# Two layers on eight cores: a guard for large scores, values and sums of the second attention in one matmul, folding and LayerNorm in one stage

## The diff under test

1. A guard. From the projected queries and keys of each attention, VectorE takes the largest absolute value of blocks of 32 and squares them; TensorE sums them by head and VectorE turns them into a bound on the scores. The result, 128 where the bound holds on every partition, is read by TensorE and VectorE when the attention starts. If it is below 128, another path first computes every row's maximum and takes it off the scores; otherwise the attention runs as before. TensorE has both paths in its program and branches.
2. In the second attention the values of each head lie beside 32 columns of ones, so one matmul of 64 columns gives values and sums; two heads fill one bank, and two banks hold the four heads. The sums then lie on other partitions than the values and are copied over.
3. Folding and LayerNorm of the second layer are one stage, with the LayerNorm's first steps ahead of the folding.

```diff
+class Bound:
+    def take(self, v, n, pair):
+        v.reduce_max(self.tops[:, 16 * n:16 * n + 32].rearrange("p (t a) -> p t a", t=2),
+                     pair.rearrange("p t (a b) -> p t a b", b=32), axis=AX.X, apply_absolute_value=True).then_inc(self.top, 1)
+        if n == self.n - 2:
+            v.wait_ge(self.top, self.n // 2)
+            v.tensor_mul(self.tops[:, :], self.tops[:, :], self.tops[:, :]).then_inc(self.squared, 1)
+    def norms_pe(self, pe):
+        pe.wait_ge(self.squared, 1)
+        n = 8 * self.n
+        for b in range(2):
+            pe.matmul(self.k.bank(6 + b, n), self.k.blocks[:, :], self.tops[:, b * n:b * n + n]).then_inc(self.mm, 1)
+    def norms_dve(self, v):
+        v.wait_ge(self.mm, 2)
+        for b in range(2):
+            v.reduce_max(self.norm[:, b:b + 1], self.k.bank(6 + b, 8 * self.n), axis=AX.X).then_inc(self.read, 1)
...
+    def count_pe(self, pe):
+        pe.wait_ge(self.read, 4)
+        pe.matmul(self.k.bank(6, 1), self.k.onesb[:, :], self.held[:, :]).then_inc(self.mm, 1)
+    def count_dve(self, v):
+        v.wait_ge(self.mm, 3)
+        v.tensor_copy(self.k.safe[:, self.which:self.which + 1], self.k.bank(6, 1)).then_inc(self.read, 1)
...
 first_projections: VectorE's loop over n (96 outputs, VectorE reads the even ones)
+                a = n - n_pair
+                if 0 <= a < n_qk:
+                    vec.wait_ge(evv, a // 2 + 1)
+                    vec.wait_ge(eva, a // 2 + 1)
+                    bound.take(vec, a, pair(a))
+                if n == n_norm:
+                    bound.norms_dve(vec)
+                elif n == n_count:
+                    bound.count_dve(vec)
...
-                    s.activation(ab[:, :], staged(a), AF.Abs, accum_out=k.absum[:, i:i + 1]).then_inc(suma, 1)
+                    s.activation(k.psum[:, 2048:3072], staged(a), AF.Abs, accum_out=k.absum[:, i:i + 1]).then_inc(suma, 1)
...
 both attentions, TensorE
+            safe = pe.value_load(k.safe[0:1, 0:1])
...
+            def usual(here):
+                run(range(ng - 8))
+                ahead = here()
+                run(range(ng - 8, ng + lag))
+                return ahead
+            def other():
+                all_scores()
+                run(range(ng + lag), True)
+            either(k, pe, safe > 127, usual, other)
+            with pe.If(safe < 0):
+                pe.drain()
...
 both attentions, VectorE
+            with vec.If(vec.value_load(k.safe[0:1, 0:1]) < 128):
+                for c in range(H * KC):
...
 fold_and_layernorm: the order on TensorE (turn, fold) and VectorE (steps, fold)
+        for n in range(turned["x", 10]):
+            turn(n)
+        for i in range(14):
+            steps(i)
+        for n in range(16 * 3):
+            fold(n)
+            if n in (7, 15, 23):
+                steps(14 + n // 8)
+            if n in (15, 23):
+                turn(turned["x", 11 + n // 16] - 1)
+            if n == 31:
+                steps(17)
+                steps(18)
+                for t in (13, 14, 15):
+                    turn(turned["x", t] - 1)
...
+                q.dma_start(out=xi[:, b * D:(b + 1) * D], in_=x_tm[tc * 128:(tc + 1) * 128, :]).then_inc(ld[b], 16)
...
 low_rank_projections
+        def _(g):
+            g.memset(zv[:, :], 1.0).then_inc(one, 1)
+            bound.smaller_blocks(g, blk)
...
-                    vec.tensor_copy(target(n), k.bank(n % 4)).then_inc(evv, 1)
+                    vec.wait_ge(one, 1)
+                    for b in range(2):
+                        c = vec.tensor_copy(*by_token(n, b))
+                    c.then_inc(evv, 1)
+                a = n - 4
+                if 0 <= a < n_fm:
+                    vec.wait_ge(evv, a // 2 + 1)
+                    vec.wait_ge(eva, a // 2 + 1)
+                    bound.take(vec, a, (zq, zk)[a // 16][:, a % 16 * 512:a % 16 * 512 + 1024].rearrange("p (t n) -> p t n", t=2))
...
 attention_and_routing: values and finish
-                    if i >= 1 and part[0][0][1:] == (0, 0):
-                        pe.wait_ge(cp, 2 * i)
-                    for bank, ones in ((5, False), (6, True)):
-                        for (i_, j, kc), o in part:
-                            lhs = k.onesb[:, 0:w] if ones else zv[:, kc * 512 + (g * P + j) * w:kc * 512 + (g * P + j) * w + w]
-                            m = pe.matmul(k.bank(bank)[j * w:j * w + w, :], lhs,
-                                          p[:, (n % nr) * 1536 + o:(n % nr) * 1536 + o + 512],
-                                          start=kc == 0, stop=kc == KC - 1)
+                    for (i_, j, kc), o in part:
+                        if i >= 1 and kc == 0 and j % 2 == 0:
+                            pe.wait_ge(cp, 2 * i - (j == 0))
+                        m = pe.matmul(k.bank(5 + j // 2)[j % 2 * HD:j % 2 * HD + HD, :],
+                                      zv[:, kc * 1024 + (g * P + j) * HD:kc * 1024 + (g * P + j) * HD + HD],
+                                      p[:, (n % nr) * 1536 + o:(n % nr) * 1536 + o + 512], start=kc == 0, stop=kc == KC - 1)
...
-                v.reciprocal(inv[:, :], raw[:, 512:1024]).then_inc(rc, 1)
-                v.wait_ge(rc, 2 * i + 1)
+                mine = [(r, raw[r:r + R, b * 512:b * 512 + 512]) for r, b in ((0, 0), (64, 0), (32, 1), (96, 1))]
+                for r, b in ((0, 0), (64, 0), (32, 1), (96, 1)):
+                    other = r + (-R if b else R)
+                    v.tensor_copy(inv[r:r + R, :], raw[other:other + R, b * 512:b * 512 + 512]).then_inc(rc, 1)
+                v.wait_ge(rc, 9 * i + 4)
+                v.reciprocal(inv[:, :], inv[:, :]).then_inc(rc, 1)
+                v.wait_ge(rc, 9 * i + 5)
                 o = (qi % 2) * 2048 + g * 512
-                v.tensor_mul(y[:, o:o + 512], raw[:, 0:512], inv[:, :]).then_inc(rc, 1)
+                for r, values in mine:
+                    v.tensor_mul(y[r:r + R, o:o + 512], values, inv[r:r + R, :]).then_inc(rc, 1)
```

More of the change, by code:

```diff
@@ L21 @@
 NZERO = 16
+FAR = -1e30
+SAFE = 64.0
 class Prog:
@@ L100, in _ @@
             g.memset(k.ustrictb[:, :], 1.0).then_inc(made, 1)
-            g.wait_ge(made, 4)
+            g.memset(k.far[:, :], FAR).then_inc(made, 1)
+            g.memset(k.blocks[:, :], 0.0).then_inc(made, 1)
+            g.wait_ge(made, 6)
+            for i in range(2):
+                g.memset(k.blocks[i * HD:i * HD + HD, i * HD:i * HD + HD], 1.0).then_inc(made, 1)
+                g.wait_ge(made, 7 + i)
+            for sign in (1, -1):
+                g.affine_select(out=k.far[:, :], in_=k.far[:, :], compare_op=ALU.is_ge, fill=0.0,
+                                base=0, pattern=[[sign, 128]], channel_multiplier=-sign).then_inc(made, 1)
+                g.wait_ge(made, 9 if sign == 1 else 10)
             g.affine_select(out=k.ident[:, :], in_=k.ident[:, :], compare_op=ALU.not_equal, fill=1.0,
@@ L204, in first_projections, with either @@
+def either(k, eng, cond, usual, other):
+    nc = k.nc
+    k.nbuf += 1
+    label = lambda part: f"either{k.nbuf}_{part}"
+    eng.br_cond(cond, label("usual"), label("other"))
+    nc.enter_bb(label("usual"))
+    ahead = usual(eng.mark_branch_hint_location)
+    eng.br(label("end")).branch_hint(ahead)
+    nc.enter_bb(label("other"))
+    other()
+    eng.br(label("end"))
+    nc.enter_bb(label("end"))
 def first_projections(k, x_tm, wqkv, xln, q, kk, v, w1, w2):
     nc = k.nc
-    *ind, mm, eva, evv, suma, sumv, sts, agg, sqr, rsd, nrm, tr, ev = k.sems(
+    *ind, mm, eva, evv, suma, sumv, sts, agg, sqr, rsd, nrm, tr, ev, tpd, sqd, bmm, brd = k.sems(
@@ L462, in values, with run @@
                 m.then_inc(av, 1)
[L464 to L468, removed]
+            def run(ns, exact=False):
+                for n in ns:
+                    if n < ng:
+                        scores(n, exact)
+                    if n in due:
+                        values(due[n])
+            def usual(here):
[9 more added lines that the diff above has]
+                pe.drain()
         @block.scalar
@@ L481, in _ @@
             tri = k.stair[:, 384:512]
+            with vec.If(vec.value_load(k.safe[0:1, 0:1]) < 128):
+                for c in range(H * KC):
+                    vec.wait_ge(found, c + 1)
+                    vec.reduce_max(top[:, c:c + 1], k.psum[:, c % 2 * 2048:c % 2 * 2048 + c % KC * 128 + 128],
+                                   axis=AX.X).then_inc(seen, 1)
+                vec.wait_ge(seen, H * KC)
+                vec.tensor_scalar_mul(top[:, :], top[:, :], -1.0).then_inc(seen, 1)
             def mask(n):
@@ L838, in _, with fold_and_layernorm, order @@
             order(evacuate, gelu, lambda n: None)
-def fold_low_rank(k, W, wqz, wkz, wvz, woz, bqk, bvz, bo, spare):
+PLACE = (0, 2, 1, 3)
+def fold_and_layernorm(k, W, x_tm, xln, wqz, wkz, wvz, woz, bqk, bvz, bo, wo, wot, raw, nb=6):
     nc = k.nc
     lw, lo, lv, lb = k.fold_landed
```

(117 more changed lines are left out.)

253 lines of the change are left out of this document (132 added, 121 removed).

## The computation

```python
# layer 0: causal attention, 16 heads of 64
att = jnp.einsum('bhqd,bhkd->bhqk', q, k) * D_HEAD ** -0.5
att = att + (1.0 - tril)[None, None] * -1e9
w = jax.nn.softmax(att, axis=-1)
y = jnp.einsum('bhqk,bhkd->bhqd', w, v)
...
# layer 1: attention without a mask, 16 heads of 64 brought down to rank 32
zq, zk, zv = q @ V, k @ V, v @ V
att = jnp.einsum('bhqr,bhkr->bhqk', zq, zk) / jnp.sqrt(32)
att = jax.nn.softmax(att, axis=-1)
y_r = jnp.einsum('bhqk,bhkr->bhqr', att, zv)
y = (y_r @ U.T).transpose(0, 2, 1, 3).reshape(B, T, D)
return y @ Wo.T + bo
...
x = x + attention0(layernorm(x)); x = x + ffn0(layernorm(x))
x = x + attention1(layernorm(x)); x = x + experts(layernorm(x))
```

## The kernel as it stood

| | |
|---|---|
| median of 3 runs | 4003.42 us (4001.99 to 4008.2) |
| the profiled execution | 4023.69 us |
| its span, slowest core (core 4) | 4022.1 us (cores: 3878.0 to 4022.1) |
| TensorE matmul busy | 3274.8 us, 81% |
| VectorE busy | 1102.9 us, 27% |
| ScalarE busy | 1318.5 us, 33% |
| GpSimd busy | 255.0 us, 6% |

### Its profile

How to read it: one execution, slowest core, us unless ns; L and a number is a source line. 1 busy time by engine, 2 the same in 40 slices (tenths; PEclk the granted TensorE clock), 3 DMA queues, 4 the chain that set the end, 5 groups by cost and what they waited for, 6 DMA issues and landing times. The chain is left out here.

```text
span 4022.1 us, 50766 instructions; the slowest of 8 cores (3878.0 to 4022.1 us)
## 1 busy us (share of the span) xinstructions
PE 3274.8 (81%) x19108; PEld 1550.8 (39%) x19284; DVE 1102.9 (27%) x1685; ACT 1318.5 (33%) x1505; POOL 255.0 (6%) x295
## 2 busy tenths in 40 slices
PE   6988886799974987888858888789999988899830
PEld 3433333444432412221224354446645644344520
DVE  4456647621006213242331111112201111121104
ACT  2477834432102297778622011111111202111000
POOL 0000000000000000000001011100000011000103
PEclk9998898999985998778769998889999999999965
DMA  7893047511128098111119799994456879944697
GB/s 175 269 280 114 1 141 230 178 68 61 42 59 142 5 173 293 37 43 43 43 42 168 110 163 165 166 144 63 63 89 106 126 116 167 143 69 70 95 132 253
DMA packets 327387, 487.32 MB, mean 121 GB/s; under 512 B 27392, under 2 KB 233216, under 8 KB 327040
## 3 DMA queue, kind: packets, MB, share of 16 engines
q0 software_dynamic: 216624, 234.93, 39.6%
q1 hardware_dynamic: 110416, 247.80, 19.0%
HBM read 582.32 MB, written 118.49 MB: 174 GB/s over the span
## 5 line engine op out<-in xcount | busy, mean ns | idle before, releaser
L1532 PE MATMUL ps<-ex_xT,m_ring 128*128 128x384 bf16 (+2 forms) x6112 | 1033.7, 333 | 123.8 <-issue 59.8
L1532 PEld LDWEIGHTS ps<-ex_xT,m_ring 128*128 128x128 bf16 x6144 | 594.7, 101 | 563.2 <-issue 157.7
L1575 PE MATMUL ps<-m_ring,ex_h 128*128 128x512 bf16 x2252 | 510.9, 388 | 57.2 <-DMA m_ring<-L_ffn_w_down 32.3
L1208 ACT ACTIVATE ar_p<-ps 128x1536 bf16<-128x1536 f32 (+1 forms) x410 | 480.2, 1272 | 125.8 <-PE ps L1123 121.3
L1648 DVE TENSOR_TENSOR ex_h<-ps,ex_h 128x384 bf16<-128x384 f32 (+3 forms) x384 | 214.0, 558 | 975.2 <-ACT ex_h L1617 975.0
L1617 ACT ACTIVATE ex_h<-ps 128x384 bf16<-128x384 f32 (+3 forms) x384 | 188.3, 491 | 824.3 <-PE ps L1532 823.9
L1575 PEld LDWEIGHTS ps<-m_ring,ex_h 128*128 128x128 bf16 x2304 | 228.7, 100 | 336.8 <-issue 79.0
L476 ACT ACTIVATE at_p<-ps 128x1536 bf16<-128x1536 f32 (+3 forms) x200 | 253.3, 1331 | 68.9 <-PE ps L442 67.1
L1123 PE MATMUL ps<-b_zq,b_zk 32*128 32x512 bf16 x1024 | 185.5, 438 | 65.9 <-ACT ar_p L1208 63.1
L787 PE MATMUL ps<-f_xln,f_w1t 128*128 128x512 bf16 x995 | 228.8, 384 | 9.4 <-ACT f_h L832 6.0
L801 PE MATMUL ps<-f_w2t,f_h 128*128 128x512 bf16 x1002 | 226.6, 382 | 1.5 <-issue 0.5
(11 more groups left out here) (221 smaller groups left out, 2558.0 us busy)
## 6 DMA issues: line engine op xcount, KB each, us to landing
m_ring<-L_ffn_w_gate POOLq DMA_DIRECT2D x64, 1024.0 KB, 28.8
m_ring<-L_ffn_w_up POOLq DMA_DIRECT2D x64, 1024.0 KB, 35.8
m_ring<-L_ffn_w_down POOLq DMA_DIRECT2D x64, 1024.0 KB, 29.8
fp_in<-L_ffn_W SPq DMA_DIRECT2D x64, 512.0 KB, 5.8
xg<-at_zrow SPq DMA_DIRECT2D x16, 2048.0 KB, 23.7
f_in<-L_ffn_W SPq DMA_DIRECT2D x64, 512.0 KB, 4.8
ye<-ar_zrow SPq DMA_DIRECT2D x16, 2048.0 KB, 20.3
ex_xs<-xg SPq DMA_DIRECT2D x11, 1024.0 KB, 14.0
```

The costliest lines, as they stand in the source:

```text
L1208: s.activation(p[:, (n % nr) * 1536:(n % nr) * 1536 + width[n]], k.psum[:, start(n):start(n) + width[n]], AF.Exp, scale=scale).then_inc(ex, 1)
L1532: m = pe.matmul(k.bank(2 * (i % 3) + half, w), weight_slot(ring, s)[:, dc * 512 + f % 4 * 128:dc * 512 + f % 4 * 128 + 128], xT[:, dc * CA ...
L1575: m = pe.matmul(k.bank(3 * dh + t % 3), h[:, fc * CAP + t * 128:fc * CAP + t * 128 + 128], weight_slot(ring, s0 + fc // 8)[:, (fc % 8) * 5 ...
```

## A guess before measuring

The prediction took TensorE to set the pace in most of the second attention, with ScalarE the bound after the change; 4003 - 105 (second attention) - 20 (merged stage) + 12 (guard) = 3890 us, range 3845 to 3935.

## Timing with the edit

The kernel now needs 0.86% more time.

The changed kernel takes 4040.64 us (median of 7 runs, from 4033.0), against 4004.35 us before on the same chip. The ratio is 1.0086, 95% interval 1.0062 to 1.0110: 0.9% slower, where 3% faster was forecast. On each chip, runs in which a die was disturbed are left out of the ratio.

What follows compares the result with a forecast made beforehand.

Steps and rivals of the forecast that it cites:

- the 105 us that the second attention was to lose: Second attention: with ScalarE as the bound and stalls at each chunk's projections, the stage should lose about 105 us.
- 95 to 190 of it: Second attention: halving 2048 matmuls of values and sums removes a quarter to a half of TensorE's 377.7 us.
- let ScalarE become the bound: Second attention: after the halving, ScalarE sets the length, 410 exponentials at 1.18 us making 484 us.
- VectorE's longer finish: Second attention: seven added operations of about 0.69 us per item, counted as stalls at each chunk's projections.
- TensorE set the pace in most of it: Second attention before the change: TensorE sets the pace in most of the stage, with ScalarE close behind.
- The 1.18 us that the forecast took for an exponential: Second attention: time per ScalarE instruction, from 51 instructions between 1420 and 1480 us at clock 0.96.
- Its 484 us: Second attention: ScalarE's time for 410 exponentials at 1.18 us each, once it is the bound.
- a way to a slower kernel: Second attention: 64-column matmuls cost what two did, finish holds TensorE every item, guard costs 15 us; slower: chance 0.03.
- Its 4075 us: Whole kernel in the slower case: 4003 + 77 + 15 - 20 = 4075 us, ScalarE's wait unchanged.
- not 77: Second attention in the slower case: longer finish holds TensorE at every item, 16 x 4.8 us.
- The merged stage: Folding and LayerNorm: one stage fills VectorE's 49.7 us wait for fold matmuls, but gains 20 us, not 50.
- The guard: Both attentions: constants, last reductions and counts, and two TensorE branches add 10 to 15 us, 12 in the sum.
- the two small parts together: Guard and merged folding and LayerNorm: 12 us added and 20 us won, a forecast gain of 8 us.

## Afterwards

### Why the prediction was wrong

**The term that failed is the 105 us that the second attention was to lose; it took 71 us more.** The forecast halved the 2048 matmuls of values and sums, put their time on TensorE at 377.7 us, took 95 to 190 of it away, and let ScalarE become the bound. The step that failed is this price of the new matmuls, worked out from the old ones at an unchanged clock, and with it the place of VectorE's longer finish, which was put all but off the path. The new matmuls took no time off TensorE: the granted clock of the stage fell from 0.84 to 0.59, and 1024 of them held TensorE for 326.6 us where 2048 old ones had held it for 302.2. And the finish held the stage up. With the values, sums and finish of before put back and all else changed the kernel took 0.9915 of the time before, 68 us less than the full change, and the stage 603.5 us instead of 673.0: the loss is in these two.

**The new matmuls: 29 us, with the clock.** With only the new matmuls in place (and the old finish, the sums not brought to their rows) the stage took 632.8 us instead of 603.5. Its clock was 0.61 instead of 0.84, and on core 4, between the first and the last score, half as many matmuls of values and sums held TensorE for 307.1 us where the old ones held it for 287.3. In most plain stretches of the changed kernel TensorE was busy for 10.00 of 10 us at the lower level, 1.2 GHz, and a group of scores took 1.25 us. With every matmul of values and sums issued twice, 1024 more, the stage's clock was 0.90 instead of 0.59, a group took 1.09 us, and the stage was 27 us shorter than with each issued once: 646.4 us, as long as with the old matmuls and the same finish (645.6 us). So what the new matmuls cost came back with the clock. With the score matmuls doubled instead, also 1024 more, the clock stayed at 0.56 and the stage took 822.7 us; why the one came with a higher clock and the other did not is open. The Trainium skill, page "TensorE: Matmul & The Clock Gate", section "What's actually happening", has the ratio set "based on how busy the PE has been recently". Read by the busy share of the profile, a TensorE that is never idle would then run at 2.4 GHz. The trace does not agree: TensorE was busy 10.00 of 10 us at 0.50. The measurement decides.

**What the halving is worth near one clock: little.** The 377.7 us are the sum of two groups, 189.4 us for the values and 188.3 for the sums, that overlap in time; together they are 302.2 us. The busy time of the matmuls of values and sums alone in plain stretches near clock 1.00 on core 4, first of the kernel before (L1138), then of the changed one (L1362; length, busy time of PE and PEld, clock, DMA share, GB/s):

```profile
1490.00:1510.00 20.00, 10.66 (x88) 1.95 (x84) 1.00 1.02 312
```

```profile
1510.00:1520.00 10.00, 4.80 (x23) 1.17 (x23) 0.96 1.05 348
```

Two old matmuls took 242 ns (10.66 us for 88), a new one in their place 209 ns, 14% less. For 1024 that is an estimate of 34 us of TensorE's time, and not of the stage's, where the forecast had 95 to 190. At 0.50 a new one took 321 ns (6.42 us for 20, between 1440 and 1450 us of the changed kernel). So the new matmuls do overlap little, and that keeps the gain small; the loss against before comes with the clock. What the stage would take with each issued once at the old clock no run shows.

**The bound was read right for half of the stage.** The forecast had TensorE set the pace in most of it. On core 4 of the kernel before, a plain stretch and then the three stretches with the steps of projection and routing (length, then busy time of PE, PEld, DVE, ACT, POOL, then clock, DMA share, GB/s):

```profile
1490.00:1500.00 10.00, 7.93 (x67) 2.04 (x63) 0.00 (x0) 10.00 (x10) 0.00 (x0) 1.00 1.01 285
```

```profile
1540.00:1650.00 110.00, 93.84 (x579) 30.12 (x581) 42.03 (x65) 73.85 (x64) 0.00 (x0) 0.74 0.53 184
1710.00:1800.00 90.00, 78.89 (x521) 26.40 (x526) 34.31 (x50) 64.61 (x55) 0.00 (x0) 0.79 0.13 48
1870.00:1960.00 90.00, 80.65 (x506) 27.66 (x506) 32.01 (x47) 61.80 (x52) 0.00 (x0) 0.75 0.13 47
```

In the plain stretches ScalarE was the bound already. 90 of its 126 us of idle time lay in the other three, 290 of 615 us, where the finish, the projections and the LayerNorm wait for one another. The 1.18 us that the forecast took for an exponential are 60 us of length over 51 instructions; ScalarE's 57.2 busy us over 51 are 1.12. Its 484 us for all 410 are still near the 480.2 us of the rows, so this did not decide the outcome.

**The longer finish of an item is the larger half of the loss.** The forecast saw the seven added operations of VectorE and priced them at 4.8 us for an item, but put them on the path only at the projections of the chunks, inside a gain. They are 3.7 us: four copies of 0.42 us, and four products of 0.68 in place of one of 0.69. Measured with the old matmuls, the longer finish alone made the stage 42 us longer, 645.6 against 603.5, which is 70% of 16 x 3.7 = 59 us; with the new matmuls it made it 40 us longer. On core 4, with the old matmuls, the waits of TensorE for VectorE's results at projections and transposes grew from 27.5 to 51.7 us, TensorE's busy time grew by 31 us at a lower clock, 0.80 for 0.86, and ScalarE's wait for scores grew from 100.6 to 143.7 us. The forecast also named a way to a slower kernel: new matmuls that overlap so little that each costs what two did, and a finish that holds TensorE at every item. It named both places of the loss. The size was near as well, 319 ns for a new matmul and 295 for two old ones, but the reason was not: at a like clock a new one costs less than two, and the granted clock, which it did not reckon with, made up the rest. Its 4075 us were too much, as the finish cost 42 us and not 77.

**The merged stage: near the forecast.** 20 us were forecast, because weights and tokens share the DMA engines. The low-rank projections began 26.8 us earlier on core 4, and the second attention 23 us earlier in the mean of eight cores (guard included). VectorE's wait for the fold matmuls shrank from 49.7 to 12.5 us, and a wait for tokens came in its place, 7.1 to 27.5 us. The groups of the merged stage on core 4, 1165 to 1297 us:

```profile
L1086 DVE CAST m_ring<-ps 128x256 bf16<-128x256 f32 x48 | 16.5, 413 | 12.5 <-PE ps L999 12.5
...
L1048 DVE BATCH_NORM_STATS2 fo_st<-fo_x 128x6 f32<-128x512 f32 x16 | 11.1, 692 | 27.5 <-DMA fo_x<-x 27.5
```

**The guard: priced too high, harmlessly.** 12 us were forecast. The first attention began 2.3 us later on core 4, and the low-rank projections with their guard took 94.0 us against 93.6. The large reductions, 48 of 1.21 us each, lie in time that VectorE had. 32 of them belong to the first attention: between 120 and 220 us VectorE was busy for 79.5 us instead of 49.3, with TensorE at 99.5 of 100 us (core 4):

```profile
120.00:220.00 100.00, 99.46 (x462) 44.98 (x461) 79.54 (x87) 43.85 (x81) 0.00 (x0) 1.00 0.81 258
```

With values, sums and finish put back and all else changed the kernel took 0.9915 of the time before (0.9885 to 0.9944), 34 us less, where 8 us were forecast for the two small parts together. They are a gain, and the part that was to bring the most is the main cause of the outcome: 68 us, of which the stage shows 42 for the longer finish and 29 for the matmuls that run at the lower clock. These lengths are means of eight cores in one profiled execution of each kernel.

### What to carry to other kernels

Before taking matmuls out of a stage that other engines pace, look at the granted clock there in windows of some 10 us, before and after. Here half as many, wider matmuls came with a clock of 0.59 instead of 0.84, and a TensorE busy for 10.00 of 10 us gave no sign of it. Do not add up groups that overlap in time: two of 189.4 and 188.3 us held the engine for 302.2. Ask too where the paced engine waits: what is taken off TensorE is worth nothing in stretches where ScalarE is busy all the time. A matmul that is merged must not leave its results on rows where the next engine pays for the difference: here a product on 32 partitions took 683 ns and one on 128 took 693. And an engine at a third of its time can still be the cause of a loss: here 3.7 us more of VectorE's work for each of 16 items made the stage 42 us longer, because TensorE's next steps wait for what stands behind it.

### What the hardware showed that was not expected

- TensorE was busy 10.00 of 10 us at a granted clock of 0.50 in most plain stretches, with 2.5 matmuls of 32 x 128 and 2.5 of 128 x 64 weights to a group. With the latter doubled the clock was 1.00 in such stretches, with the former doubled it was 0.55 over the stage (core 4).
- The experts' stage, which no edit touched, took between 1690 and 1715 us (mean of eight cores) in the profiled executions of kernels with the same tokens. No run explains it.
- Why the clock rose with the one doubled and not with the other is open: the score matmuls differ from the values' in rows, columns and place in the order.
